# Eight-expert layer behind a head-mixing attention: from all experts for every row to 39 tiles of routed rows in two passes

### What does this kernel compute?

```python
x = L0_attn_x                                  # (2, 8192, 1024)
xn = _layernorm(x)
# attention over the 4 heads of one row, not over rows
q, k, v = xn @ Wq + bq, xn @ Wk + bk, xn @ Wv + bv     # each (b, s, h=4, d=1024)
c, sn = cos(phase), sin(phase)                          # (h, d)
scores = (einsum('bshd,bsgd->bshg', q*c, k*c) + einsum('bshd,bsgd->bshg', q*sn, k*sn)) / 32
out = einsum('bshg,bsgd->bshd', softmax(scores), v)
s = swapaxes(out, 1, 2).reshape(b, s, h*d) @ Wo + bo    # mixes 4 rows of the sequence into one
# experts: E, DFF, TOPK = 8, 4096, 2
logits = einsum('btd,ed->bte', xn, Wr)
probs = softmax(logits)
topk_vals, topk_idx = top_k(probs, 2)
gate = one_hot(topk_idx) weighted by topk_vals / topk_vals.sum()
h = silu(einsum('btd,efd->btef', xn, W1))               # W1 (8, 4096, 1024)
y = einsum('btef,edf->bted', h, W2)                     # W2 (8, 1024, 4096)
g = silu(einsum('bte,bted->btd', gate, y))
return x + s * g
```

### What does the change do?

Rows are computed for their two experts only. The router moves into the stage of queries and keys: from the 6th group on, each group also normalizes, transposes and scores 128 rows of the feed-forward part, and in the 22nd to 25th group VectorE ranks the experts of all rows at once, counts the rows of each expert and gives every (row, expert) pair a slot. An expert gets as many tiles of 128 slots as its rows need, at least one; 39 tiles hold any split of 4096 pairs. GpSimd scatters the normalized rows by 32 indirect DMAs into `xslot`, zeroed before.

The experts then run in two passes over the 39 tiles, the first with hidden units 0 to 2047 and the second with the rest, so that half an expert's weights (128 x 32768 in bf16) fit one of two parts of SBUF. A pass has 20 steps of two tiles (the last of one), a step four blocks `j` of 512 hidden units; a unit (one tile, one block) is 8 matmuls of 128x512, a SiLU, 4 transposes of the 128x512 result and 8 matmuls of 128x512. There are 312 units. Which part of SBUF holds a tile's expert is known only at run time, so TensorE adds an offset to a register before each of the matmuls and reads the weights at that address. In each step and block GpSimd issues two gathers of 128 rows of 8192 fp32 (4 MB read, 2 MB written as bf16), one into each part, with row numbers computed on the chip; where no new weights are due the row numbers lie out of bounds and nothing is moved. TensorE always waits for a step's gathers into a block before its first unit in that block. There are 312 gathers, behind four plain loads of the first expert's blocks. The sums of the first pass go to `ypart` in HBM in fp32 and come back in the second, and its transposed rows go through `xts`.

Values, mixing and output projection come last, with four `wo_s` buffers where there were eight. There the two expert results of each row are gathered from `yfin`, weighted, passed through SiLU and multiplied onto the attention output as it leaves PSUM; the stored attention output is gone, and so is the read-back at the end.

The diff, cut to its core (left out are layout, semaphores, the arithmetic of ranks and tables, and the host's rearrangement of weights):

```diff
+NB = 4 * SS
+NK = 40
 PI2 = 1.5707963267948966
+FAR = 4096.0
 SBUF0 = 16512
...
+def tiles_of(K):
+    hf, k = K // 20, K % 20
+    return [hf * ST + s for s in (2 * k, 2 * k + 1) if s < ST]
+
+
+UNITS = [(K, j, t, T) for K in range(NK) for j in range(4) for t, T in enumerate(tiles_of(K))]
+KOF = {T: K for K in range(NK) for T in tiles_of(K)}
+RING = {T: 2 * (K % 2) + t for K in range(NK) for t, T in enumerate(tiles_of(K))}
...
+    wx = [[nc.dram_tensor(f"wx{hf}{j}", [(9 - hf) * 128, 8192], F32, kind="ExternalInput").ap()
+           for j in range(4)] for hf in range(2)]
...
+    xslot = nc.dram_tensor("xslot", [ST * 128, D], BF16, kind="Internal").ap()
+    xts = nc.dram_tensor("xts", [ST * 128, D], BF16, kind="Internal").ap()
+    ypart = nc.dram_tensor("ypart", [ST * 128, D], F32, kind="Internal").ap()
+    yfin = nc.dram_tensor("yfin", [ST * 128, D], F32, kind="Internal").ap()
...
+                        e.wait_ge(s_zt, 1)
+                        e.dma_start(out=xslot.rearrange("(s p) d -> p s d", p=128),
+                                    in_=zt.unsqueeze(1).broadcast_to([128, ST, D])).then_inc(s_z, 16)
...
+                            dst = ypart if T < ST else yfin
+                            m = T % ST
+                            e.dma_start(out=dst[m * 128:(m + 1) * 128, :],
+                                        in_=yst[RING[T]]).then_inc(s_yst[RING[T]], 16)
...
+                            if s + 2 < ST:
+                                m = s + 2
+                                e.dma_start(out=xs[m % 2],
+                                            in_=xslot[m * 128:(m + 1) * 128, :]).then_inc(s_xs[m % 2], 16)
+                            e.wait_ge(s_xe, s + 1)
+                            e.dma_start(out=xts[s * 128:(s + 1) * 128, :],
+                                        in_=xtt[RING[s]]).then_inc(s_xst[RING[s]], 16)
...
+                for t in range(16):
+                    for k in range(2):
+                        c = 16 * k + t
+                        e.indirect_dma_start(
+                            out=xslot[:, :],
+                            out_offset=bass.IndirectOffsetOnAxis(ap=idx[:, c:c + 1], axis=0),
+                            in_=xnr[t], in_offset=None,
+                            bounds_check=last_slot, oob_is_err=False
+                        ).then_inc(s_scat[c % 4], 16)
...
+                for K in range(NK):
+                    hf, k = K // 20, K % 20
+                    for j in range(4):
+                        if K > 0:
+                            e.wait_ge(s_pd, ENDS[(K - 1, j)] + 1)
+                        for q in (1, 0):
+                            if q == 0 and K in (0, NK - 1):
+                                continue
+                            c = 152 + q if k == 0 else ((k - 1) * 4 + j) * 2 + 1 - q
+                            e.indirect_dma_start(
+                                out=wbuf[:, (q * 4 + j) * 8192:(q * 4 + j + 1) * 8192],
+                                out_offset=None,
+                                in_=wx[hf][j][:, :],
+                                in_offset=bass.IndirectOffsetOnAxis(ap=gidx[:, c:c + 1], axis=0),
+                                bounds_check=last_row[hf], oob_is_err=False
+                            ).then_inc(s_wg[j], 16)
+                        if K == NK - 1:
+                            for dc in range(2 * j, 2 * j + 2):
+                                e.dma_start(out=wv_s[:, dc * 4096:(dc + 1) * 4096],
+                                            in_=wv_p[dc]).then_inc(s_wv[dc], 16)
...
+                                e.indirect_dma_start(
+                                    out=y0, out_offset=None, in_=yfin[:, :],
+                                    in_offset=bass.IndirectOffsetOnAxis(ap=idx[:, t:t + 1], axis=0),
+                                    bounds_check=last_slot, oob_is_err=False
+                                ).then_inc(s_y0, 16)
+                                e.indirect_dma_start(
+                                    out=y1, out_offset=None, in_=yfin[:, :],
+                                    in_offset=bass.IndirectOffsetOnAxis(ap=idx[:, 16 + t:17 + t], axis=0),
+                                    bounds_check=last_slot, oob_is_err=False
+                                ).then_inc(s_y1, 16)
...
+                def slot_rows_transpose(s):
+                    k = EVN[("X", s)]
+                    e.wait_ge(s_xs[s % 2], 16 * (s // 2 + 1))
+                    if k >= 2:
+                        after_event(e, k - 2)
+                    for c in range(8):
+                        i = e.transpose(tbk[k % 2][:, c * 128:(c + 1) * 128],
+                                        xs[s % 2][:, c * 128:(c + 1) * 128], eyeb)
+                    i.then_inc(s_t, 1)
...
+                def layer1(u):
+                    K, j, t, T = UNITS[u]
+                    r = RING[T]
+                    if j == 0:
+                        e.reg_load(base[r], part[0:1, T % ST:T % ST + 1])
+                        if T < ST:
+                            e.wait_ge(s_xe, T + 1)
+                        else:
+                            e.wait_ge(s_xl[r], 16 * (NTH[T] - NTH0[r]))
+                    if t == 0:
+                        if K == 0:
+                            e.wait_ge(s_wp[j], 16)
+                        e.wait_ge(s_wg[j], 16 * (2 * K + 1 if K < NK - 1 else 2 * K))
+                    if u >= 2:
+                        e.wait_ge(s_sil, u - 1)
+                    else:
+                        e.wait_ge(s_blke, 256)
+                    for dc in range(8):
+                        with e.register(f"w1_{u}_{dc}") as place:
+                            e.reg_add(place, base[r], j * 16384 + dc * 1024)
+                            v = e.snap(place, donate=True, min_val=SBUF0 + R_W,
+                                       max_val=SBUF0 + R_W + 131072 - 1024,
+                                       guaranteed_mod_val=0, out_of_modulus=32)
+                            i = e.matmul(hbk[u % 2], xtt[r][:, dc * 128:(dc + 1) * 128],
+                                         wbytes[:, bass.ds(v - (SBUF0 + R_W), 1024)].bitcast(BF16),
+                                         start=(dc == 0), stop=(dc == 7))
+                    i.then_inc(s_h, 1)
+
+                def transpose_h(u):
+                    k = EVN[("T", u)]
+                    e.wait_ge(s_sil, u + 1)
+                    if k >= 2:
+                        after_event(e, k - 2)
+                    for fc in range(4):
+                        i = e.transpose(tbk[k % 2][:, fc * 128:(fc + 1) * 128],
+                                        hb[u % 2][:, fc * 128:(fc + 1) * 128], eyeb)
+                    i.then_inc(s_t, 1)
+
+                def layer2(u):
+                    K, j, t, T = UNITS[u]
+                    r = RING[T]
+                    e.wait_ge(s_hte, u + 1)
+                    if j == 0 and K == 0:
+                        e.wait_ge(s_atn, 4)
+                    elif j == 0:
+                        e.wait_ge(s_ye, tiles_of(K - 1)[min(t, len(tiles_of(K - 1)) - 1)] + 1)
+                    for fc in range(4):
+                        for nh in range(2):
+                            with e.register(f"w2_{u}_{fc}_{nh}") as place:
+                                e.reg_add(place, base[r], j * 16384 + 8192 + fc * 2048 + nh * 1024)
+                                v = e.snap(place, donate=True, min_val=SBUF0 + R_W,
+                                           max_val=SBUF0 + R_W + 131072 - 1024,
+                                           guaranteed_mod_val=0, out_of_modulus=32)
+                                i = e.matmul(yb[t][:, nh * 512:(nh + 1) * 512],
+                                             hT[u % 2][:, fc * 128:(fc + 1) * 128],
+                                             wbytes[:, bass.ds(v - (SBUF0 + R_W), 1024)].bitcast(BF16),
+                                             start=(j == 0 and fc == 0), stop=(j == 3 and fc == 3))
+                    i.then_inc(s_pd, 1)
...
+                                             wo_s[q % 4][:, j * 512:(j + 1) * 512],
...
+                        if 5 <= u < 21:
+                            if b == 0:
+                                ffn_transpose(u - 5, 0)
+                            if b == 2:
+                                ffn_transpose(u - 5, 1)
+                            if b == 5:
+                                ffn_logits(u - 5)
+                        if u == 23 and b == 1:
+                            routing_sums()
...
+                for u in range(NB):
+                    if u + 1 < NB:
+                        layer1(u + 1)
+                    transpose_h(u)
+                    if u in ROWS_AFTER:
+                        slot_rows_transpose(ROWS_AFTER[u])
+                    if u >= 1:
+                        layer2(u - 1)
+                layer2(NB - 1)
...
+                def silu_h(b):
+                    e.wait_ge(s_h, b + 1)
```

(176 more changed lines are left out.)

867 lines of the change are left out of this document (501 added, 366 removed).

### What does the profiler show before the change?

One profiled execution on the slowest core, in us unless ns is written; L12 is line 12 of the kernel. 1 busy time (PEld: TensorE's weight loads), 2 busy tenths in 40 slices (PEclk: granted clock), 3 DMA queues, 4 the chain that ended last, 5 costly groups with the idle time before them and its releaser, 6 DMA issues.

```text
span 4997.8 us, 55265 instructions; the slowest of 8 cores (4983.2 to 4997.8 us)
## 1 busy us (share of the span) xinstructions
PE 4634.8 (93%) x21824; PEld 2095.2 (42%) x21824; DVE 1191.8 (24%) x1740; ACT 931.9 (19%) x1542; POOL 315.5 (6%) x600
## 2 busy tenths in 40 slices
PE   3899999995499999999999999999999999999990
PEld 1344344442244444444444444444444444444440
DVE  3333322222521212121212121212222221212122
ACT  2333311111111111111111111111111111111111
POOL 0000000001000000100000010000000100000000
PEclk9999999997699999999999999999999999999995
DMA  4233254448122222332222223322222232222204
GB/s 99 36 59 57 46 84 78 75 74 151 32 34 34 34 34 34 48 54 35 34 34 34 34 36 52 48 34 34 34 34 34 41 54 42 34 34 34 34 1 162
DMA packets 107526, 247.53 MB, mean 50 GB/s; under 512 B 12432, under 2 KB 16656, under 8 KB 105360
## 3 DMA queue, kind: packets, MB, share of 16 engines
q0 software_dynamic: 85824, 192.99, 25.8%
q1 hardware_dynamic: 21456, 51.01, 3.7%
HBM read 424.33 MB, written 12.58 MB: 87 GB/s over the span
## 4 chain that ended last, share of the span: by engine, by line
PE 92%; DMA 3%; DVE 3%; issue 1%; ACT 1%; SPq 0%; DVEq 0%; ACTq 0%
PE bank L486 35%; PE bank L501 35%; PE bank L422 9%; PE bank L368 4%; PE bank L399 4%; PE bank L380 2%; DMA fs<-s_scr 1%; DMA fx<-xr 1%; PE bank L351 1%; DMA eyef<-eyef_h 1%; DVE fx L764 0%; DVE bst L585 0%; PE bank L462 0%; DVE bst L586 0%; DVE fg L761 0%
## 5 line engine op out<-in xcount | busy, mean ns | idle before, releaser
L486 PE MATMUL bank<-xT,w1s 128*128 128x512 bf16 x8192 | 1791.6, 379 | 3.4 <-DVE lgtm L716 3.4
L501 PE MATMUL bank<-w2s,hT 128*128 128x512 bf16 x8192 | 1789.0, 379 | 0.0
L755 DVE SCALAR_TENSOR_TENSOR acc<-bank,gate,acc 128x512 f32<-128x512 f32 x1024 | 721.8, 746 | 2798.4 <-PE bank L501 2798.3
L486 PEld LDWEIGHTS bank<-xT,w1s 128*128 128x128 bf16 x8192 | 802.2, 98 | 971.6 <-issue 7.0
L501 PEld LDWEIGHTS bank<-w2s,hT 128*128 128x128 bf16 x8192 | 801.5, 98 | 966.7
L572 ACT ACTIVATE hT<-bank 128x512 bf16<-128x512 f32 x1024 | 611.3, 597 | 2909.6 <-PE bank L486 2909.6
L422 PE MATMUL bank<-xT,wqk 128*128 128x512 bf16 x2048 | 463.4, 387 | 37.8 <-ACT xT L512 25.1
L324 POOL DMA_DIRECT2D w1s<-w1t x256 | 135.8, 567 | 3244.6 <-PE bank L501 3203.6
L422 PEld LDWEIGHTS bank<-xT,wqk 128*128 128x128 bf16 x2048 | 199.9, 99 | 294.9 <-issue 71.7
L368 PE MATMUL bank<-wv_s,xT 128*128 128x512 bf16 x1024 | 243.5, 381 | 0.9 <-ACT qk L540 0.9
L540 ACT ACTIVATE qk<-bank,bqk 128x512 bf16<-128x512 f32 x256 | 174.8, 687 | 287.4 <-PE bank L422 287.4
(11 more groups left out here) (70 smaller groups left out, 426.1 us busy)
## 6 DMA issues: line engine op xcount, KB each, us to landing
w1s<-w1t POOLq DMA_DIRECT2D x256, 256.0 KB, 10.7
w2s<-w2t POOLq DMA_DIRECT2D x256, 256.0 KB, 19.7
wo_s<-wo_p POOLq DMA_DIRECT2D x64, 512.0 KB, 8.8
fx<-xr SPq DMA_DIRECT2D x32, 512.0 KB, 4.5
wqk<-wqk_p POOLq DMA_DIRECT2D x7, 2048.0 KB, 18.1
x_st<-xf SPq DMA_DIRECT2D x16, 512.0 KB, 3.9
wv_s<-wv_p POOLq DMA_DIRECT2D x8, 1024.0 KB, 23.7
bvp<-bv_h SPq DMA_DIRECT2D x32, 256.0 KB, 4.5
```

The lines of the kernel that those rows point to most:

```text
L486: i = e.matmul(bank[fc % 2][:], w1s[par][:, dc * 1024 + fc * 128:dc * 1024 + fc * 128 + 128], xnT_ffn[:, dc * 2048 + g * 512:dc * 2048 + g ...
L501: i = e.matmul(bank[4 + 2 * (y % 2) + nh][:], hT[:, fc * 512 + ts * 128:fc * 512 + ts * 128 + 128], w2s[par][:, fc * 1024 + nh * 512:fc * ...
L755: e.scalar_tensor_tensor(a, bank[4 + 2 * (y % 2) + nh][:], gate[:, t * 8 + ex:t * 8 + ex + 1], a, ALU.mult, ALU.add).then_inc(s_ya, 1)
```

### How fast was the old version?

| | us |
|---|---|
| time before, median of 3 runs | 5226.94 |
| lowest and highest of them | 4995.69, 5922.91 |
| span of the profiled execution, slowest core | 4997.8 |
| span of its fastest core | 4983.2 |

### What was predicted before the run?

The prediction took TensorE to bound the kernel before (busy 3539.0 of 3545 us in the expert stage). It summed 618 (first stage) + 1450 (experts) + 602 (values and projection) + 30 (end) = 2700 us, range 2500 to 3000.

### Did it help?

The kernel now needs 43.6% less time.

| | us |
|---|---|
| time after, median of 4 runs | 2822.2 (lowest 2816.08) |
| time before in the same comparison, median of 4 runs | 5178.94 (lowest 4995.69) |
| ratio after to before | 0.5644, 95% interval 0.5633 to 0.5655 |
| span of the profiled execution, slowest core (core 3) | 2814.3 |
| spans of the other cores | 2758.6 to 2812.4 |

The kernel is 1.77 times as fast. The ratio leaves disturbed runs out, on both sides; the medians contain them. The forecast of 2700 us, range 2500 to 3000, held.

A forecast was written before the change was run, and what follows sets the result against it.

The forecast's parts named there:

- fewer matmuls at the same pace: Expert stage: 4992 matmuls of 128x512 are left of 16384, 1078 us at 0.216 us each.
- TensorE's own time: Expert stage: remaining matmuls 1078 us plus 1560 added transposes, at most 201 us; TensorE alone needs 1080 to 1280 us.
- the bound: Expert stage: 1560 added transposes take at most 201 us, from eight in 1.03 us at about half the granted clock.
- DMA time: Expert stage: 134 MB of weights keep all DMA engines busy about 896 us, 92 MB more 334 us; together 1230 us.
- The claim that followed: Expert stage: DMA and TensorE times can overlap only if spread evenly; they aren't, as steps with new weights bring two blocks.
- Waits for weights: Expert stage: loads asked for 19 us ahead, one takes 18.1 us; second of a pair 10 us late, twice per 16 runs.
- 1450 us for the stage: Expert stage: time forecast with two waits of some 10 us for each of 16 runs; register steps may add to it.
- Register steps: Expert stage: a register step ahead of each matmul may add to the 1450 us; no size given.
- The first stage: Queries and keys 603 us plus about 15 for routing, 618 us; the old router stage of 155 us goes.
- The last stage: Values and projection 572 us plus 30 for less lead with four output weight buffers, 602; the end 30 instead of 123.
- The way to a slower kernel: Expert stage: gathers never hidden, 156 x 18.1 us on top of 1175 make it 4000 us, kernel 5250; slower: chance 0.01.

### Why was the prediction right, and where it was off?

**The main cause: fewer matmuls at the same pace.** The expert stage had 16384 matmuls of 128x512 at 0.216 us and kept TensorE busy for 3539.0 of 3545 us. The change leaves 4992. The kernel before cut to 10 of its 32 expert pieces, 5120 matmuls and nothing else changed, took 2568.8 us, 2427 less than the lowest time before (4995.7). This is more than the whole gain of the change (2816.1, 2180 less). Against that kernel, moving the router and the gating saved 155 and 29 us more, the first stage took 26 longer, and the new form of the experts took 405 back.

The pace of 0.216 us is also the one that the Trainium skill, TensorE: Matmul & The Clock Gate, gives for 512 columns at full clock, 215.7 ns (section on the gap of 56 ns); the traces before and after agree.

The forecast total of 2700 us is 114 below the profiled kernel's 2814: 14 of these are of the first stage, 63 of the experts, 37 of what follows them.

**TensorE's own time.** Forecast: 1080 to 1280 us. With all weight gathers issued but no weights moved, the stage took 1201 us on core 3; 312 units (one tile and one block of 512 hidden units each) at the 3.68 us that they take where nothing waits, and the transposes of the tiles, sum to 1166. A transpose took 0.056 us and not the 0.129 of the bound, which had been read at half clock.

**DMA time.** Forecast: 1230 us of all engines, as much as TensorE's work. Measured: 71% of 1513 us, 1074. The rates were taken from the kernel before and were too low: GpSimd's queue moved 133.68 MB in 53.3% of 1500 us, 0.167 MB per us of all engines where 0.150 was assumed, and the other queue 90.45 MB in 17.1%, 0.353 where 0.276 was assumed. The claim that followed, that the stage is not limited by bytes in total but by loads that come in bursts, was half right: over the stage the engines had time to spare, but a single load was too slow for its lead, and while one came (655.4 to 674.0 us) they were busy for 95%.

**Waits for weights.** The forecast let a load be asked for five units (19 us) before its use and land in 18.1 us, so that the first load of a pair is in time and the second some 10 us late, twice for each of the 16 stretches of tiles with one half of an expert's weights: 320 us. Measured on the slowest core were 49 waits of 4.8 us on average, 237 us. The lead was too long in the forecast: where nothing waits, TensorE uses a block 13.8 us after GpSimd began the first of the two gathers into it (2065.08 to 2078.86 us), four units of 3.68 us less the time to begin, and not five. The size of a single load was about right: in the chain of waits of this core, 28 of 34 gathers landed 14 to 21 us after their issue; the other six, issued behind other loads, took 27 to 35. So most loads are late by a few us, the first of a pair too: 46 of the waits belong to the 60 gathers that bring weights, and three, at the end, to loads of value weights in the same queue. Two runs show it. With half the bytes per gather the expert stage of core 3 fell from 1513 to 1218 us and its waits from 237 to 36. With the blocks reordered so that loads are mostly not back to back, its waits only went from 49 to 48 and from 237 to 188 us, and the kernel took 2763.8 us where it had taken 2816.1.

**The clock behind the waits.** This term was missing. After 37 of the 49 waits the first eight matmuls took 3.0 to 3.57 us and not 1.73; 3.57 is their time at a granted clock of 0.50. After seven short waits, of 2.5 us at most, they took no longer than elsewhere. Over the stage TensorE was busy for 99 us more than the 1166 of its work at full clock. With no weights moved the clock was 0.99 and 11 of the 99 us were left. The forecast's 1450 us for the stage came near 1513 in part by luck. Its 320 us of waits were 83 too many, which hid most of the 99 us of slow clock that were left out; the rest of the difference is 36 us of work at full clock (1166 where 1450 - 320 = 1130 was assumed) and 11 us of other idle time.

**Register steps.** The forecast left open what the register addition ahead of each matmul costs. No cost can be seen: with the weights' addresses fixed when the program is built, eight matmuls took the same 1.73 us, the first eight after a wait the same 3.57, and the kernel 2827.1 us.

**The first stage.** Forecast 618 us, measured 602 to 632 by core. The ranking and the tables, some 60 short operations on VectorE, were not the cost. On three cores, the slowest among them, ScalarE and TensorE were held up while GpSimd issued 32 scatters mostly 1.24 us apart; ScalarE of the slowest stood still in three waits for 42.5 us in all. On the other five TensorE waited 5.3 to 10.2 us for the last panel of query and key weights, whose load was queued behind the scatters. With this load put ahead of the scatters and the scatters 1.7 us apart on average, all cores began the experts by 595.5 us. The two changes were made together, so what each is worth on the three cores isn't shown, and by what path the scatters hold up the other engines isn't settled.

It moved the end little (2808.7 us where it had been 2816.1), since the expert stages of the cores, from the first to the last matmul of the first layer, differ by 62 us among themselves (1457 to 1519) and for the same core by up to 41 us between two kernels with the same experts (core 0: 1471, and 1512 in the kernel with spaced scatters). With no weights moved they are nearly equal (1187 to 1196). That the cores slow one another at the memory is likely for the second difference, but was only argued. For the first, the cores' rows differ, and so may the steps in which their loads fall; no run separates the two.

**The last stage.** Forecast 602 + 30 us, measured 669. TensorE was busy for 576.2 us and waited 72.4 us for VectorE's evicted values in 17 places: VectorE takes the gated sums in the same order as the evictions, and each gather of expert results is issued only when ScalarE has passed the sum before on. The chain of the kernel after shows one:

```profile
2204.87 1.07 ACT fg L875
...
2205.98 0.70 issue
2206.68 0.99 POOL y L525
2207.67 1.75 issue
2209.42 4.93 DMA y<-yfin,idx
...
2214.44 0.06 DVE y L1106
...
2215.65 0.70 DVE v_sb L1067
2216.34 0.35 issue
2216.69 1.02 PE bank L686 x4
```

One buffer for `y0` and `y1` makes this chain. It was read from the trace and not tested. The smaller number of output weight buffers, for which 30 us were set aside, cost little: 1.2 us of TensorE's waits are put down to `wo_s`, though the chain passes through its loads in a few places, the longest 10.61 us.

**The way to a slower kernel,** gathers that are never hidden even where they move nothing, didn't come: with no weights moved at all, the gathers landed in 2.1 us (median).

### What carries over to other kernels?

Where a stage is TensorE at full pace, its time follows the number of matmuls, and skipping work by run-time routing can be worth almost its share, even with addresses from registers and gathers that mostly move nothing: here 30% of the matmuls were left, and 34% of the stage's time where no weights were moved. With the weights it was 43%. The price comes back at the loads: compare the time in which one block lands with the time between the moment its buffer is free and its use, for each block and not for the stage's total of bytes. Take that lead from the order in which the program issues its work, and not from the number of units alone: here it was 13.8 us and not 19. And charge the waits with the slow clock behind them: here 237 us of waits brought up to 99 more.

### What did the runs show of the hardware that was not expected?

- An indirect gather whose 128 row numbers all lie out of bounds lands in 2.1 us (median); 42824 packets of 0.63 MB, nearly all of them its, took 2.1% of the DMA engines over 1100 us.
- The page's line of HBM traffic says 1534.93 MB read for the kernel after and the same 1534.93 for the kernel that gathers no weights, so it counts what the instructions name and not what moves.
- While 32 scatters of 256 KB were issued, ScalarE and TensorE were held up on three cores (ScalarE's three longest waits are 34 to 43 us in all) and hardly on the other five. On the three, GpSimd issued the 32 within 40 to 41 us, on the five within 44 to 45. With the scatters spread over 53 to 55 us, and the last panel's load ahead of them, no core was held up.
